# Expert slots in the order of their tokens, with gather, q and the first fp4 stage in the experts' blocks

### Which function is being tuned?

```python
x = x + 0.5 * moe(ln(x))          # layer 0: experts, first time
x = x + causal_attention(ln(x))   # q, k, v: 16 heads of 16
x = x + 0.5 * moe(ln(x))          # the same experts, second time
x = x + 0.5 * fp4_ffn(ln(x))      # 256 -> 704 -> 256, weights and activations rounded to FP4
x = x + linear_attention(ln(x))
x = x + 0.5 * fp4_ffn(ln(x))

def moe(x):                       # W1 (4, 256, 1024), Wo (1024, 256)
    e = argmax(x @ W_router, -1)
    h = gelu(x @ W1[e] + b1[e])
    return layer_norm(h @ Wo + bo + x) * gamma + beta
```

### What was edited?

Slots are now numbered by the tile in which their first token stands: a slot begins when its expert has used up the 128 rows of the one before. So the tokens of tiles 0 to t lie in the first t + 4 slots. The table of slots is made with small matmuls between VectorE's steps at the end of routing. The table of result rows is made on VectorE in step 1 of the expert stage. GpSimd gathers tile t as soon as the first t + 4 slots are stored, during the experts. In layer 0 the joins, moments and normalizations of q also run between the slots, and q's projections follow the last slot in the same block. In layer 1 the first fp4 stage starts five steps before the experts' last slot in the same block; buffers of it take the place of the raw weights. Both runs of warm-up matmuls at these places go. The last fp4 stage stays a phase of its own.

The core of the diff:

```diff
+def interleave(eng, *placed):
+    events = []
+    for order, (start, n, unroll, loop, stages) in enumerate(placed):
+        deepest = max(stage[0] for stage in stages)
+        others = [o[0] + o[1] + max(g[0] for g in o[4]) for o in placed[:order]]
+        head = -(-max(deepest + 2, *(end - start for end in others), 0) // unroll) * unroll
+        tail = n - n % unroll
+        looped = loop and tail > head
+        for s in range(n + deepest):
+            if not looped or not head <= s < tail:
+                events.append((start + s, order, s, None))
+            elif s == head:
+                events.append((start + s, order, s, tail))
+        assert not looped or all(start + tail <= o[0] for o in placed[order + 1:])
...
+    def step(order, s, phase, static):
+        _, n, unroll, _, stages = placed[order]
+        for k, stage, *every in stages:
+            p = (phase - k) % unroll
+            if (not static or 0 <= s - k < n) and (not every or (s - k) % every[0] == 0 if static else not every or p % every[0] == 0):
+                stage(s - k, p)
+    for _, order, s, tail in sorted(events, key=lambda e: e[:3]):
+        unroll = placed[order][2]
+        if tail is None:
+            step(order, s, s % unroll, True)
+        else:
+            with eng.Fori(s, tail - unroll + 1, unroll) as r:
+                for u in range(unroll):
+                    step(order, r + u if u else r, u, False)
...
+            q.link(dve.tensor_copy(counts[:], psA[0][:, EXPERTS:EXPERTS + 1]))
+            q.done(dve.tensor_copy(st.count[:], psA[0][:, 0:EXPERTS]))
+            dve.wait_ge(summed, 1)
+            q.link(dve.tensor_scalar(begun_i[:], psA[1][:, 0:2], float(P - 1), None, ALU.add))
+            q.done(dve.tensor_scalar(room[:], psA[1][:, 2:3], -float(P), None, ALU.add))
+            q.link(dve.tensor_scalar(begun_i[:], begun_i[:], 7, None, ALU.logical_shift_right))
+            q.link(dve.tensor_copy(begun[:], begun_i[:]))
+            q.done(dve.tensor_tensor(flag[:], begun[:, 1:2], begun[:, 0:1], ALU.subtract))
+            q.link(dve.tensor_tensor(flag_bf[:], begun[:, 1:2], begun[:, 0:1], ALU.subtract))
+            q.link(dve.tensor_scalar(from_row[:], begun[:, 0:1], float(P), room[:], ALU.mult, ALU.min))
+            q.done(dve.tensor_tensor(from_row[:], from_row[:], st.region_col[:], ALU.add))
+            q.done(dve.tensor_scalar(diagonals[:, 0, :], st.ident_bf[:], begun[:, 0:1], None, ALU.mult))
+            dve.wait_ge(positioned, 1)
+            q.done(dve.tensor_scalar(is_slot[:], st.slot_f[:], psL[0][:, 0:1], flag[:], ALU.is_equal, ALU.mult))
+            q.done(dve.tensor_scalar(diagonals[:, 1, :], st.ident_bf[:], psL[0][:, 0:1], flag[:], ALU.mult, ALU.mult))
             q.end()
-            dve.tensor_copy(st.result_row[:], resultf[:])
-            dve.tensor_copy(st.expert_of[:], whichf[:])
-            dve.tensor_copy(st.row_of[:], rowf[:])
+            dve.wait_ge(slotted, 1)
+            dve.tensor_copy(st.expert_of[0:1, :], psL[1][0:1, 0:SLOTS])
+            dve.tensor_copy(st.row_of[0:1, :], psL[1][0:1, P:P + SLOTS])
+            dve.wait_ge(spread, 1)
+            dve.tensor_copy(st.begun[:].rearrange("p a t e -> p (a t e)"), psT[0][:, 0:2 * P])
...
+            pe.wait_ge(tabled, COUNTS)
+            for i, mask in enumerate((st.ahead_bf, st.upto_bf, st.any_bf)):
+                mm = pe.matmul(psA[1][:, i:i + 1], mask[:], counts[:], start=True, stop=True)
+            mm.then_inc(summed, 1)
+            pe.wait_ge(tabled, FLAGS)
+            pe.matmul(psL[0][:, 0:1], st.upper_bf[:], flag_bf[:], start=True, stop=True).then_inc(positioned, 1)
+            pe.wait_ge(tabled, MARKS)
+            pe.matmul(psL[1][0:1, 0:SLOTS], st.expert_col[:], is_slot[:], start=True, stop=True)
+            pe.matmul(psL[1][0:1, P:P + SLOTS], from_row[:], is_slot[:], start=True, stop=True).then_inc(slotted, 1)
+            pe.wait_ge(tabled, DIAGONALS)
+            pe.matmul(psT[0][:, 0:2 * P], st.ones_bf[:], diagonals[:].rearrange("p a q -> p (a q)"), start=True, stop=True
+                      ).then_inc(spread, 1)
...
+        def place_results(t, p):
+            if t > 0:
+                return
+            c = Chain(dve, rowed, ROWED).at(0)
+            begun, number = st.begun[:, 0], st.begun[:, 1]
+            each = lambda a: a.unsqueeze(1).broadcast_to([P, TILES, EXPERTS])
+            region = each(st.region_f[:, 0, :])
...
+            c.link(dve.tensor_reduce(rows[:], old, AX.X, ALU.add))
+            c.done(dve.scalar_tensor_tensor(out=st.result_row[:], in0=rows[:], scalar=-1.0, in1=st.place[:], op0=ALU.add,
+                                            op1=ALU.add))
+            c.end()
+        return ([(0, quantize_weights)] * (fp4 is not None) + [(0, take_bias), (1, place_results), (2, finish), (3, norm)] +
+                [(3, set_spare_rows)] * (fp4 is None))
...
+    def gather(pool):
+        def fetch(t, p):
+            slots = t + EXPERTS
+            if t == 0:
+                pool.wait_ge(rowed, ROWED)
+            pool.wait_ge(stored[0], 16 * ((slots + 1) // 2))
+            pool.wait_ge(stored[1], 16 * (slots // 2))
+            if t >= ring:
+                pool.wait_ge(joined, t - ring + 1)
+            pool.indirect_dma_start(st.gathered[:, t % ring, :], None, st.sorted_y[0:slots * P, :],
+                                    bass.IndirectOffsetOnAxis(ap=st.result_row[:, t:t + 1], axis=0)
+                                    ).then_inc(landed[t // GATHERED], 16)
+        def relay(t, p):
+            pool.wait_ge(landed[t // GATHERED], 16 * GATHERED)
+            pool.sem_inc(arrived, GATHERED)
+        return [(0, fetch), (GATHERED + 1, relay, GATHERED)]
...
+    def normalize_vector(dve):
+        chain = Chain(dve, moment, MOMENTS, st.pause[:])
+        def measure(t, p):
+            g, i = t // G, t // G % 2
+            c = chain.at(g)
+            dve.wait_ge(arrived, t + G)
+            if g >= 2:
+                dve.wait_ge(normed, t - G)
+            tiles = st.X[:, t:t + G, :]
+            ins = dve.tensor_tensor(tiles, st.gathered[:, t % ring:t % ring + G, :], tiles, ALU.add)
+            ins.then_inc(joined, G)
+            dve.wait_ge(joined, t + G)
+            dve.memset(c.pause, 0.0)
+            for j in range(G):
+                ins = dve.bn_stats(stats[i][:, j, :], st.X[:, t + j, :])
+            c.link(ins)
+            dve.memset(c.pause, 0.0)
+            for j in range(G):
+                ins = dve.bn_aggr(moments[i][:, j, :], stats[i][:, j, :])
+            c.link(ins)
+            c.done(dve.tensor_scalar(moments[i][:, :, 1], moments[i][:, :, 1], LN_EPS, None, ALU.add))
+            c.end()
+        def norm(t, p):
+            g, i = t // G, t // G % 2
+            dve.wait_ge(rooted, g + 1)
+            for j in range(G):
+                normalize(dve, st.V[:, t + j, :], st.X[:, t + j, :], moments[i][:, j, :],
+                          rstd[i][:, j:j + 1]).then_inc(normed, 1)
+        return [(0, measure, G), (1, norm, G)]
...
+def expert_qkv_phase(nc, st, sem):
...
-            keep_warm(pe, psQ[0], st, 45)
...
+            interleave(sp, of(e, "sync", 0, sp), of(q, "sync", SLOTS + 4, sp))
+            end(sp)
...
+            interleave(pe, of(e, "tensor", 0, pe), of(q, "tensor", SLOTS, pe))
...
+            interleave(act, of(e, "scalar", 0, act), of(q, "scalar", SLOTS + 1, act))
...
+            interleave(dve, of(e, "vector", 0, dve), of(q, "vector", SLOTS + 3, dve),
+                       (13, TILES, 4, False, normalize_vector(dve)))
...
+            interleave(pool, of(e, "gpsimd", 0, pool), of(q, "gpsimd", SLOTS + 1, pool),
+                       (6, TILES, 4, False, gather(pool)), (12, TILES, 4, False, normalize_gpsimd(pool)))
...
+def expert_feed_forward_phase(nc, st, sem):
...
-            keep_warm(pe, psGate, st, 70 if gathers else 20)
...
+        free = {"turn": ends.evacuated, "gate": ends.gelu, "up": ends.gelu, "turn_h": ends.finished, "down": ends.finished,
+                "pad": (st.fp4.turned, len(st.fp4.pieces))}
...
+            interleave(sp, of(e, "sync", 0, sp))
+            load_linear(sp)
...
+            interleave(pe, of(e, "tensor", 0, pe), of(f, "tensor", SLOTS - 5, pe))
...
+            interleave(act, of(e, "scalar", 0, act), of(f, "scalar", SLOTS - 5, act))
...
+            interleave(dve, of(e, "vector", 0, dve), of(f, "vector", SLOTS - 5, dve))
...
+            interleave(pool, of(e, "gpsimd", 0, pool), (6, TILES, 4, False, gather(pool)), of(f, "gpsimd", SLOTS - 7, pool))
...
-            run(expert_phase, "e0_")
-            with nc.sbuf_tensor("gathered", [P, TILES, D], F32) as st.gathered:
-                run(qkv_phase, "q_")
+            run(expert_qkv_phase)
             run(attention_phase, "a_")
...
-        with ExitStack() as raw:
-            st.fp4 = Fp4Weights(nc, st, raw)
-            run(route_phase, "r1_", True)
-            run(expert_phase, "e1_", st.fp4)
```

(244 more changed lines are left out.)

844 lines of the change are left out of this document (349 added, 495 removed).

### Where does the old version spend its time?

One profiled execution on the slowest core, in us unless ns is written; L12 is line 12 of the kernel. 1 busy time (PEld: TensorE's weight loads), 2 busy tenths in 40 slices (PEclk: granted clock), 3 DMA queues, 4 the chain that ended last, 5 costly groups with the idle time before them and its releaser, 6 DMA issues. The chain is left out here.

```text
span 2267.4 us, 42049 instructions
## 1 busy us (share of the span) xinstructions
PE 2080.9 (92%) x13836; PEld 1425.2 (63%) x13836; DVE 1448.1 (64%) x3940; ACT 1021.2 (45%) x2367; POOL 922.3 (41%) x1143
## 2 busy tenths in 40 slices
PE   6799996989999999987899987999979999799998
PEld 6699993534444444356799974666656666467676
DVE  4342225768888888635674227998757666588885
ACT  4233331416666666744333322333326666433332
POOL 5222227621111111216122236666546666455553
PEclk9999997979999999997999998999989999999999
DMA  5456552544444444012556542000000000000000
GB/s 172 147 201 198 191 180 85 173 105 57 58 57 57 57 57 52 7 39 73 188 187 200 190 138 65 15 14 9 0 1 2 2 2 2 2 10 9 19 19 19
DMA packets 101711, 173.60 MB, mean 77 GB/s; under 512 B 14704, under 2 KB 66320, under 8 KB 101520
## 3 DMA queue, kind: packets, MB, share of 16 engines
q1 hardware_dynamic: 95376, 154.40, 26.0%
q0 software_dynamic: 6144, 16.79, 2.4%
HBM read 136.01 MB, written 34.87 MB: 75 GB/s over the span
## 5 line engine op out<-in xcount | busy, mean ns | idle before, releaser
L1116 DVE TENSOR_REDUCE a_part_max<-a_psS 128x1 f32<-128x512 f32 (+3 forms) x608 | 362.5, 654 | 79.4 <-PE a_psS L1046 70.8
L1172 ACT ACTIVATE a_PT<-a_psE 128x512 f32<-128x512 f32 (+1 forms) x608 | 309.2, 584 | 179.0 <-PE a_psE L1060 162.1
L585 PE MATMUL e_psH<-e_xsT,e_w 128*128 128x128 f32 x2240 | 261.6, 275 | 0.0
L585 PEld LDWEIGHTS e_psH<-e_xsT,e_w 128*128 128x128 f32 x2240 | 255.8, 192 | 0.1
L594 PE MATMUL e_psY<-wo_moe,e_gT 128*128 128x256 f32 x1120 | 253.0, 379 | 0.0
L1021 POOL TENSOR_SCALAR_AFFINE_SELECT a_PT<-a_PT 128x512 f32<-128x512 f32 x128 | 81.2, 635 | 409.2 <-ACT a_PT L1172 409.2
L1040 PE MATMUL a_psS<-sk,sq 96*128 96x512 bf16 (+3 forms) x768 | 233.5, 340 | 12.5 <-DMA sk<-qk_parts 8.3
L1060 PE MATMUL a_psE<-sq,sk 98*128 98x512 bf16 (+3 forms) x768 | 224.3, 329 | 3.9 <-DMA sq<-a_maxT 1.6
L594 PEld LDWEIGHTS e_psY<-wo_moe,e_gT 128*128 128x128 f32 x1120 | 207.6, 190 | 25.4
L616 ACT ACTIVATE e_gT<-e_psH,e_bias 128x128 f32<-128x128 f32 x560 | 159.4, 368 | 136.8 <-PE e_psH L585 135.2
L664 POOL TENSOR_TENSOR e_rstd<-e_moments,minus_half 128x1 f32<-128x1 f32 x70 | 45.2, 645 | 404.1 <-DVE e_moments L129 404.1
(11 more groups left out here) (303 smaller groups left out, 3847.9 us busy)
## 6 DMA issues: line engine op xcount, KB each, us to landing
e_w<-w_in SPq DMA_DIRECT2D x70, 1024.0 KB, 5.0
sq<-qk_parts SPq DMA_DIRECT2D x96, 128.0 KB, 5.9
sk<-qk_parts SPq DMA_DIRECT2D x96, 128.0 KB, 6.6
e_xs<-sorted_x SPq DMA_DIRECT2D x70, 128.0 KB, 2.0
e_xr<-sorted_x SPq DMA_DIRECT2D x70, 128.0 KB, 4.2
sorted_y<-e_yo SPq DMA_DIRECT2D x70, 128.0 KB
X<-x_in SPq DMA_DIRECT2D x8, 512.0 KB, 6.4
qk_parts<-q_hi SPq DMA_DIRECT2D x32, 128.0 KB, 1.7
```

What stands on the lines that cost most here:

```text
L585: mm = pe.matmul(psH[p][:, n * P:(n + 1) * P], w1[p][:, k, n * P:(n + 1) * P], xsT[p][:, k, :], start=k == 0, stop=k == KD - 1)
L1116: dve.tensor_reduce(part_max[:, c, h0:h0 + heads, qt], psS[place % RING][:, 0:heads * n].rearrange("p (h k) -> p h k", h=heads), AX.X, ALU ...
L1172: act.activation(PT[kt % 2][:, h0:h0 + heads, q0:q0 + n], psE[e % RING][:, 0:heads * n].rearrange("p (h q) -> p h q", h=heads), ACT.Exp, s ...
```

### What were the times without the change?

| | |
|---|---|
| median of three runs | 2264.34 us (2263.89 to 2264.37) |
| profiled execution, its own time and span | 2269.09 us, 2267.4 us |
| granted TensorE clock, mean | 0.969 |
| busy: TensorE, VectorE, ScalarE, GpSimd | 92%, 64%, 45%, 41% of the span |
| expert up projections, L585 | 2240 matmuls, 261.6 us |
| expert down projections, L594 | 1120 matmuls, 253.0 us |

### What was predicted before the run?

TensorE was taken to set the time in the expert stages; 2264.3 us, less 63 us for the two seams, plus 6 us for added work during the slots, gave about 2207 us, range 2193 to 2224.

### Did it help?

The kernel now needs 2.3% less time.

The changed kernel takes 2210.94 us (median of four runs, 2210.69 to 2212.06), the kernel before 2264.11 us (2259.07 to 2264.37): a ratio of 0.9771, 95% interval 0.9754 to 0.9788. That is 53.2 us less, inside the predicted range; the forecast was 2207 us.

A forecast was written before the change was run, and what follows sets the result against it.

The forecast's parts named there:

- 3 us left at each: Seams behind both expert stages, 34.75 and 34.32 us: all but 3 us of each goes, saving about 63 us.
- the wait that it named: Layer 0 seam: q waits until VectorE has taken the last slot's moments, which ended 2.58 us after the last expert matmul.
- The step that missed: Expert slots of both layers: added VectorE work mostly finds room, a stall expected in layer 1's early slots; 6 us allowed.
- The first sentence of the forecast: Both expert stages: TensorE sets the time, busy 257.24 of 259 us and 254.63 of 255 us.
- the table at the end of routing: End of routing: the table made there changes the time by nothing that counts.
- The rival that the prediction held strongest: Expert slots: VectorE, in order, waits on GpSimd's relays, each of 70 slots a us longer; about 2271 us; slower given 0.03.

### Why was the prediction right, and where it was not?

The main cause is what was forecast: the gather and the normalization behind each expert stage moved into the slots (the 35 blocks of 128 rows that an expert stage takes one after the other), and the time between the last expert matmul and the first matmul of the next stage went from 34.75 to 2.44 us in layer 0 and from 34.33 to 2.85 us in layer 1, together 63.8 us. The forecast counted 3 us left at each and 63 us saved. In layer 0 the wait that it named is what is left, VectorE's moments of the last slot (0.98 us). For layer 1 it named none, and what is left there, a wait of 2.21 us for ScalarE's evacuation of the first tile, came near 3 us by luck. It isn't the missing barrier: with the block still shared, and only the gather and normalization of layer 0 put behind the last slot, the time between was 32.01 us again and the kernel took 2241.9 us in place of 2210.9 us. This was tried for layer 0 alone; that layer 1 goes by the same cause rests on its trace.

The step that missed is the loss during the slots. The forecast allowed 6 us, for stalls from VectorE's new operations in slot 1 while it quantizes weights. That stall did not come: from slot 1 to slot 9 of layer 1 the two kernels took 56.72 and 56.67 us. The loss was 9.0 us in layer 0, of which 1.5 us are transposes of q that now stand between the last slots, and 5.4 us in layer 1, 14.4 us together, and it has another cause. The load of a slot's rows stood in its queue behind the store of an earlier slot; the store waits for GpSimd, GpSimd for VectorE's normalization, and this stands in VectorE's program behind a finish that waits for a down projection. From the end of that down projection to the transposes that wait for the load, this path took 7.3 us in the kernel before (medians of its parts, added up), as long as TensorE's own work in between, 7.25 us. Whatever was added to it lengthened the slot: the gathers, beside which a load landed after 2.4 us instead of 2.0 us, and in layer 0 VectorE's joins and moments, behind which a finish came up to 1.3 us after its down projection instead of 0.1 us. With the store queued one step later, and not a single operation less, the expert stretches went from 266.5 and 265.5 to 256.5 and 257.3 us and the kernel took 2193.2 us. With the gathers of layer 1 left out, its stretch took 260.6 us (260.1 us in the kernel before). With gather, joins and normalizations of layer 0 put behind the slots, its stretch took 257.9 us (257.5 us in the kernel before); how much of its loss is the gathers' and how much VectorE's was not tried apart.

That the kernel still came within 4 us of the forecast is in part luck. The loss was 8.4 us larger than allowed, but beside the second routing (below) other stages that the forecast did not name took less, 5.2 us together in the traces, none by more than 1.9 us, and no run shows why.

The first sentence of the forecast, that TensorE sets the time in the slots since it is busy almost throughout, was therefore only half right. It showed as busy for 257.24 of 259 us, and yet in the kernel before the same slots took 253.4 us instead of 257.5 us when only the store was moved. On this the Trainium skill, page "Perfetto Trace Analysis", section "Identifying Performance Opportunities", says that TensorE's matmul occupancy is a poor measure of the distance to its limit, and has the matmul FLOPs against the peak and the share of its weight loads taken instead. This case agrees: weight loads filled 235.0 of 257.5 us (91%) before, and 237.0 of 253.4 us (94%) with the store moved, while matmuls showed as busy for 256.9 and 253.4 us.

The slower landing comes with transfers of another queue: 2.4 us beside GpSimd's gathers, 2.0 us where they were left out. The Trainium skill, page "DMA: Bandwidth & Descriptors", section "Issuing engines are not separate DMA queues", states that transfers started by different engines run on the same 16 DMA engines and interleave. The two landing times agree with this.

That the table at the end of routing would change nothing that counts held: from the count of the second routing to the first up projection it took 18.88 us before and 19.17 us after. The first fp4 stage, from its first gate projection on, got 1.95 us longer, which was not forecast; what of its start costs this was not tried. The 5.4 us that the second routing shows less is not the change's: the kernel before with only the store moved took 80.49 us there, the changed kernel 80.41 us, and the one trace of the kernel before 85.79 us. These 5.4 us are also about what lies between the difference of the two traces (58.0 us) and that of the medians (53.2 us).

The rival that the prediction held strongest, that VectorE, in order behind GpSimd's relays, holds back each of the 70 slots by a us, had the right direction and a part of the reason: the finishes that came late behind joins are such a delay. It had the size wrong, 14.4 us, and the slots were not short of VectorE's or GpSimd's time: with the store moved, the same work of both fitted into slots of 7.25 us.

### What carries over to other kernels?

When the work behind a stage can be ordered so that its input comes ready during the stage, the gain is the time from the last instruction to the first one behind it, and a barrier may be little of that: together with the warm-up matmuls 2.7 of 34.8 us here. Before work is put into a loop that "has room", follow the loop around all engines and queues and compare its length with the busiest engine's own time; busy shares of 30 or 40% say nothing of a chain that is already as long. In a queue that is issued in program order a load that has its buffer free should stand ahead of a store that waits for results: that one number, from step 4 to step 5, was worth 17.7 us here.

### What was not expected of the hardware?

One indirect gather of 128 rows per slot lengthened the landing of a 128 KB load on another queue from 2.0 to 2.4 us. With the store a step later the loads landed only after 3.7 us in layer 0 (median), and after 3.3 us in the kernel before, without gathers; why so late was not tried. Even so, once the first up projection had begun, a single slot of layer 0 waited for its rows (1.35 us) and none of layer 1. Routing with the same code, up to its count, took 80.49 us in one traced execution and 85.79 us in another. In the longer one TensorE waited 1.91 and 1.98 us for ScalarE's results where the other shows no wait for ScalarE over 0.6 us, and its granted clock fell from full (2.4 GHz) to half (1.2 GHz) during the first of these waits, about 19 us before the count, in the other about 13 us before it. Why these waits came, no run here explains.
